# The shared expert's last batch placed behind the expert blocks

## What was changed

In both expert phases steps 9 to 11 of the shared expert (the last batch) are taken out of the front and placed behind the last block, and the last batch's sum is added to x between the mixing of batches 1 and 2 (second phase) or at the start of the attention (first phase). The router keeps its weights stationary: one set of logits is 8 x 512, saved to SBUF and turned back by TensorE transposes. The routing steps stand one to three steps earlier, all weight pieces are split by step 6, the gathers have 8 slots in place of 12, and the mixed rows are loaded and mixed in halves of a batch. Waits on the end of the shared expert now name `N_FRONT`.

```diff
-AT_LOGITS = {1: 1, 3: 2, 4: 3}
-N_SCORES, N_COUNT, N_PLACE, N_INVERT = 4, 6, 7, 9
-TAKES, PUTS = 12, 8
+AT_LOGITS = {1: 1, 2: 2, 3: 3}
+N_SCORES, N_COUNT, N_PLACE = 3, 5, 5
+N_FRONT = 9
+TAKES, PUTS = 8, 8
 FIRST_PIECES = 5
 STORE_AFTER = {6: 1, 7: 2, 8: 3}
-SPLIT_AFTER = {0: (5, 6), 1: (7, 8, 9), 2: (10, 11), 3: (12, 13), 9: (14, 15), 10: (16, 17, 18)}
+SPLIT_AFTER = {0: (5, 6), 1: (7, 8), 2: (9, 10), 3: (11, 12), 4: (13, 14), 5: (15, 16), 6: (17, 18)}
...
-        xn = [sb(f"xn{s}", [P, KD, 2 * S], F32R) for s in ("hi", "lo")]
+        xn = [sb(f"xn{s}", [P, 2, KD, S], F32R) for s in ("hi", "lo")]
...
+        logits_saved = sem("logits_saved")
+        logits_turned = sem("logits_turned")
...
+        def logits_of(c):
+
+            home = slot_b[:, :, :, :].rearrange("p a m q -> p (a m q)") if c < 2 else ids_flat[:, :]
+            return home[0:E, c % 2 * 2 * S:(c % 2 + 1) * 2 * S].bitcast(F32)
...
             at = j % TAKES * D
-            half = 2 * KD * S
-            tile, at = (xn[0], at) if at < half else (xn[1], at - half)
-            return tile[:, :, :].rearrange("p k c -> p (k c)")[:, at:at + D].bitcast(F32)
+            return xn[0][:, :, :, :].rearrange("p b k c -> p (b k c)")[:, at:at + D].bitcast(F32)
...
                 for c in range(1 if first else NCH):
-                    sp.dma_start(landing_of(c).rearrange("p (a b) -> p a b", b=2 * D),
-                                 mixed[c * 2 * S:(c + 1) * 2 * S, :].rearrange("(i p w) d -> p i (w d)", p=P, w=2))\
-                        .then_inc(mixed_loaded[c], 16)
+                    for h in range(2):
+                        own = slice(h * TT // 2, (h + 1) * TT // 2)
+                        sp.dma_start(landing_of(c).rearrange("p (a b) -> p a b", b=2 * D)[:, own, :],
+                                     mixed[(2 * c + h) * S:(2 * c + h + 1) * S, :]
+                                     .rearrange("(i p w) d -> p i (w d)", p=P, w=2)).then_inc(mixed_loaded[2 * c + h], 16)
...
-                for n in range(N3):
+                for n in range(N_FRONT):
                     split_hidden(n)
+                    if n == N_FRONT - 2:
+                        gather(0)
+                        gather(1)
                     for m in split_after(n):
                         split_piece(m)
-                    if n == N3 - 2:
-                        gather(0)
-                        gather(1)
                 for j in range(2, TAKES):
                     gather(j)
                 pool.wait_ge(put_done, 1)
...
                     scatter(j)
                     if j + TAKES < NB:
                         gather(j + TAKES)
+                for n in range(N_FRONT, N3):
+                    split_hidden(n)
...
+                def save_logits(c):
+                    act.wait_ge(logits_done, c + 1)
+                    nc.scalar.activation(logits_of(c), psum[0:E, BANK_LOG, :], ACT.Copy).then_inc(logits_saved, 1)
...
+                    if n == N_FRONT:
+                        act.wait_ge(bh_done, NB)
...
                 save_block(NB - 1)
+                for n in range(N_FRONT, N3):
+                    silu(n)
+                    split_hidden(n)
...
                 def logits(c):
                     pe.wait_ge(xlo_done, c * KD + KD)
+                    if c >= 1:
+                        pe.wait_ge(logits_saved, c)
+                    three_passes(pe, psum[0:E, BANK_LOG, :], [(wr[0][:, k, :], wr[1][:, k, :]) for k in range(KD)],
+                                 [(normal_of(c, 0, k), normal_of(c, 1, k)) for k in range(KD)], True, True)\
+                        .then_inc(logits_done, 1)
+
+                def turn_logits(c):
+                    pe.wait_ge(logits_saved, c + 1)
+                    if c == 0:
+                        pe.wait_ge(xlo_done, NCH * KD)
                     for i in range(TT):
-                        tok = slice(i * P, (i + 1) * P)
                         at = (c * TT + i) * E
-                        last = three_passes(pe, psum[:, BANK_LOG, at:at + E],
-                                            [(normal_of(c, 0, k)[:, tok], normal_of(c, 1, k)[:, tok]) for k in range(KD)],
-                                            [(wr[0][:, k, :], wr[1][:, k, :]) for k in range(KD)],
-                                            c == 0 and i == 0, c == NCH - 1 and i == TT - 1, skip=True)
-                    last.then_inc(logits_done, 1)
+                        last = pe.transpose(psum[:, BANK_PREP, at:at + E], logits_of(c)[:, i * P:(i + 1) * P], ident[0:E, 0:E])
+                    last.then_inc(logits_turned, 1)
...
-                        pe.wait_ge(sum_done, NCH)
+                        pe.wait_ge(sum_done, NCH - 1)
...
                 logits(0)
-                for n in range(N3):
+                for n in range(N_FRONT):
                     gate(n)
                     if n in AT_GATE:
                         turn_tokens(*AT_GATE[n])
+                    if n == N_COUNT:
+                        count()
+                    if n >= N_FRONT - 2:
+                        for g in range(2):
+                            invert(2 * (n - N_FRONT + 2) + g)
                     up(n)
                     if n in AT_UP:
                         turn_tokens(*AT_UP[n])
...
                         logits(AT_LOGITS[n])
                     if n >= LAG:
                         down(n - LAG)
-                    if n == N_COUNT:
-                        count()
-                    if n in (N_INVERT, N_INVERT + 1):
-                        for g in range(2):
-                            invert(2 * (n - N_INVERT) + g)
-                for n in range(N3 - LAG, N3):
+                    if n == N_SCORES:
+                        for c in range(NCH):
+                            turn_logits(c)
+                for n in range(N_FRONT - LAG, N_FRONT):
                     down(n)
-                    turn_taken(n - N3 + LAG)
+                    turn_taken(n - N_FRONT + LAG)
...
                 block_down(NB - 1, experts[NB - 1])
+                for n in range(N_FRONT, N3):
+                    gate(n)
+                    up(n)
+                    if n > N_FRONT:
+                        down(n - 1)
+                down(N3 - 1)
...
                 if first:
-                    for c in range(1, NCH):
+                    dve.wait_ge(x_loaded[1], 16)
+                normalise_start(dve, nc, x, TT, TT, 1, stats[:, TT:2 * TT, :], moments[:, :, TT:2 * TT],
+                                rstd[:, :, TT:2 * TT], TT, stats_done, moments_done, rstd_done)
+                normalise_finish(dve, nc, 1, rstd[:, :, TT:2 * TT], rstd_done)
+                apply(1)
+                if first:
+                    for c in range(2, NCH):
                         dve.wait_ge(x_loaded[c], 16)
-                normalise_start(dve, nc, x, TT, NT - TT, 1, stats[:, TT:, :], moments[:, :, TT:], rstd[:, :, TT:], TT,
-                                stats_done, moments_done, rstd_done)
-                normalise_finish(dve, nc, 1, rstd[:, :, TT:], rstd_done)
-                apply(1)
+                normalise_start(dve, nc, x, 2 * TT, NT - 2 * TT, 2, stats[:, 2 * TT:, :], moments[:, :, 2 * TT:],
+                                rstd[:, :, 2 * TT:], 2 * TT, stats_done, moments_done, rstd_done)
                 if first:
                     dve.wait_ge(consts_loaded, CONSTS)
                     dve.wait_ge(made, MADE + 2)
-                for n in range(N3):
+                for n in range(N_FRONT):
+                    if n == N_FRONT - 1:
+                        list_tokens()
+                    hidden(n)
+                    if n in AT_UP:
+                        split_tokens(*AT_UP[n])
+                    if n == 0:
+                        normalise_finish(dve, nc, 2, rstd[:, :, 2 * TT:], rstd_done)
                     if n < 2:
                         apply(n + 2)
-                    hidden(n)
-                    for at in (AT_UP, AT_GATE):
-                        m = n + (at is AT_GATE)
-                        if m in at:
-                            split_tokens(*at[m])
+                    if n + 1 in AT_GATE:
+                        split_tokens(*AT_GATE[n + 1])
                     if n >= LAG and (n - LAG) % NSH == NSH - 1:
                         add((n - LAG) // NSH)
                     if n == N_SCORES:
...
                     if n == N_SCORES + 1:
                         choose((1,))
                         weigh()
-                    if n == N_PLACE - 1:
+                    if n == N_PLACE:
                         place_tokens()
-                    if n == N_PLACE:
                         list_blocks()
                     if n == N_PLACE + 1:
                         mark_slots(0)
...
                         mark_slots(2)
                         mark_slots(3)
                         find_owners()
-                    if n == N_PLACE + 3:
-                        list_tokens()
-                add(NCH - 1)
```

(108 more changed lines are left out.)

## What the kernel has to compute

```python
x = x + 0.5 * ffn(layernorm(x))
x = x + attention(layernorm(x))      # 16 heads of 16, ALiBi bias, causal
x = x + 0.5 * ffn(layernorm(x))

def ffn(xf):                          # T = 2048 tokens
    scores = sigmoid(xf @ gate_w.T)                       # 8 experts
    topk_w, topk_idx = top_k(scores, 2)
    topk_w = topk_w / topk_w.sum() * 2.5
    shared = silu(xf @ shared_wg.T) * (xf @ shared_wu.T) @ shared_wd.T      # 352 hidden units
    h = silu(xf @ exp_wg[e].T) * (xf @ exp_wu[e].T)       # 176 hidden units, for each expert e
    routed = sum over the two chosen e of topk_w * (h @ exp_wd[e].T)
    return shared + routed
```

## The kernel as it stood

| | before |
|---|---|
| median of 3 executions | 731.69 us (725.74 to 732.40) |
| the profiled execution: its time, its span | 727.29 us, 725.5 us |
| its mean granted TensorE clock | 0.889 |
| TensorE matmul busy | 582.6 us, 80% |
| VectorE busy | 401.6 us, 55% |
| ScalarE busy | 293.0 us, 40% |
| GpSimd busy | 296.7 us, 41% |

### Its profile

The page is one execution under the profiler, slowest core; times in us unless marked ns, Lnnn a source line. Parts: engine busy times, 40 slices in busy tenths (PEclk is TensorE's granted clock), DMA queues, the critical chain, the costliest instruction groups (busy, mean ns, idle before and its releaser), DMA issues. The chain is left out here.

```text
span 725.5 us, 13171 instructions
## 1 busy us (share of the span) xinstructions
PE 582.6 (80%) x4618; PEld 469.6 (65%) x4618; DVE 401.6 (55%) x1016; ACT 293.0 (40%) x688; POOL 296.7 (41%) x295
## 2 busy tenths in 40 slices
PE   3899859999906569998898999976689968999950
PEld 2688749889804447566467666644568857999940
DVE  5726914554447397756774854703852763454527
ACT  3362315555402206525352652652344222555530
POOL 5463487777508532100200110000436277777730
PEclk9999969999957957999889999979598996999985
DMA  9431123353225896604640770000243003333338
GB/s 253 148 92 48 33 81 105 106 183 102 82 73 176 217 254 174 101 2 131 151 71 10 222 121 2 3 1 1 69 148 110 1 10 95 102 103 104 108 94 311
DMA packets 49710, 76.17 MB, mean 105 GB/s; under 512 B 7312, under 2 KB 29520, under 8 KB 49616
## 3 DMA queue, kind: packets, MB, share of 16 engines
q1 hardware_dynamic: 38448, 47.93, 22.6%
q0 software_dynamic: 10688, 27.28, 14.5%
q10 hardware_dynamic: 512, 0.13, 0.1%
HBM read 46.28 MB, written 29.10 MB: 104 GB/s over the span
## 5 line engine op out<-in xcount | busy, mean ns | idle before, releaser
L1715 DVE TENSOR_REDUCE peak<-psum 128x1 f32<-128x512 f32 x224 | 91.1, 483 | 25.4 <-PE psum L1438 24.8
L1425 PE MATMUL psum<-kx,qx 63*128 63x256 f32 (+2 forms) x256 | 88.8, 431 | 6.1 <-DMA qx<-extended_qk 4.4
L1438 PE MATMUL psum<-mask_b,ident_b 64*128 64x128 bf16 x1024 | 79.0, 237 | 0.0
L1180 POOL DMA_DIRECT2D qx<-extended_qk x16 | 9.4, 592 | 157.7 <-DMA extended_qk<-qklo 143.7
L1473 PE MATMUL psum<-qx,kx 64*128 64x512 f32 (+1 forms) x128 | 57.6, 485 | 15.7 <-DMA qx<-neg_peak 8.8
L1338 ACT ACTIVATE probs<-psum 128x896 f32<-128x896 f32 x64 | 58.8, 919 | 26.7 <-PE psum L1438 26.3
L1425 PEld LDWEIGHTS psum<-kx,qx 63*128 63x128 f32 x256 | 44.4, 209 | 15.9 <-issue 4.8
L1438 PEld LDWEIGHTS psum<-mask_b,ident_b 64*128 64x128 bf16 x1024 | 41.1, 103 | 19.5 <-issue 9.0
L120 PE MATMUL psum<-a_eguhi,a_xnlo 128*128 x156 | 49.2, 357 | 3.1 <-issue 1.8
L120 PE MATMUL psum<-b_eguhi,b_xnlo 128*128 x156 | 49.2, 357 | 3.0 <-DVE b_xnlo L951 1.7
L1560 PE MATMUL psum<-probs,vx 128*32 128x128 f32 (+3 forms) x512 | 42.6, 486 | 1.6 <-DVE peak L1715 1.0
(11 more groups left out here) (350 smaller groups left out, 1828.3 us busy)
## 6 DMA issues: line engine op xcount, KB each, us to landing
extended_qk<-qkhi SPq DMA_DIRECT2D x32, 256.0 KB, 5.9
kx<-extended_qk SPq DMA_DIRECT2D x16, 384.0 KB, 4.9
qx<-extended_qk POOLq DMA_DIRECT2D x16, 384.0 KB, 9.0
extended_qk<-qklo SPq DMA_DIRECT2D x16, 256.0 KB, 6.4
probs<-mixed SPq DMA_DIRECT2D x3, 1024.0 KB, 16.0
raw<-in_wg SPq DMA_DIRECT2D x16, 176.0 KB, 2.4
raw<-in_wu SPq DMA_DIRECT2D x16, 176.0 KB, 2.7
raw<-in_wd SPq DMA_DIRECT2D x16, 176.0 KB
```

The costliest lines, as they stand in the source:

```text
L1180: eng.dma_start(dst.bitcast(F32), extended_qk[b % 2, n, feats].rearrange("(h d) g c -> (d g) h c", d=HD))\
L1425: pe.matmul(psum[:, bank, col:col + keys], qx[q // 2 % 2][u][rows, j, i * P:(i + 1) * P], kx[q // 2 % 2][u][rows, j, 0:keys], start=col == ...
L1438: last[t] = pe.matmul(out, ident_b[half_of(t), h, :], mask_b[half_of(t), h, which, :], start=False, stop=h == 1, skip_group_check=True)
L1715: last = nc.vector.reduce_max(peak[:, at:at + 1], psum[:, ring[m % len(ring)], col:col + (i + 1) * P], AX_X)
```

## Expected

The prediction took each front to be bound by TensorE's chain of steps and summed 2 x (14 + 5 + 2 - 3) - 7 = 29 us at best, keeping about 23 from 729: 706 us, range 694 to 719.

## On the chip

New time over old: 1.0084, so slower.

| | before | after |
|---|---|---|
| median of 20 executions | 727.3 us | 731.15 us (725.49 to 737.89) |
| ratio to the kernel before | | 1.0084, 95% interval 1.0053 to 1.0115 |
| the profiled execution's span | 725.5 us | 732.0 us |
| TensorE matmul busy, GpSimd busy | 582.6, 296.7 us | 576.3, 307.1 us |

A forecast was written before the change was run, and what follows sets the result against it.

The forecast's parts named there:

- The move saves 14 us per front: Each front: taking out three shared-expert steps, 4.7 us each, shortens it by 14 us; they run behind the blocks instead.
- The routing chain costs 3 us per phase: Each front: scores at step 3, lists at step 8, five steps where it had six; 3 us of waits per phase.
- Splitting all weights by step 6 frees 5 us per front: End of each front: earlier weight splits free 5 us of the 7.7 us in which TensorE is idle.
- The tails lose 3 and 4 us: Behind the blocks: the moved steps do not fit whole; 3 us lost in the first tail, 4 in the second.
- Eight gather slots are enough at 3.6 us a block: Expert blocks: eight gather slots suffice at a block pace of 97.3 / 27 = 3.6 us.
- Stationary router weights save 2 us: Router in each front: keeping its weights stationary saves 2 us more per phase.
- The way it could end slower: Routing chain and GpSimd, not TensorE, set the fronts; only tails grow: 734 us; slower by over 1% had chance 0.03.

## Review

### Why the prediction was wrong

The prediction was 706 us, range 694 to 719; measured were 731.15 us, 0.8% slower than before and not 3% faster. The main cause: the fronts (each expert phase up to its first gather) hardly got shorter, 2.3 us in the second phase and not at all in the first. They lost 16 to 18 us of TensorE work each, but 14.5 us of waits in TensorE's queue took its place in the second front (0.6 us before), at the count of tokens per expert and at the four list passes, the products that make the list of token rows. With these two kinds of passes put behind the up and down products of their step, and nothing else altered, the kernel took 720.0 us, a ratio of 0.9913 (0.9869 to 0.9957). Even so it is 0.9% faster than before and not 3%: the placement explains 1.7 of the 4 points that the forecast missed by.

- *The move saves 14 us per front.* Mechanism right, size too large in this kernel: with the three steps put back into the front and all else as changed, the first block starts 9.1 and 10.5 us later than in the changed kernel, and the kernel took 740.9 us, ratio 1.0209 (1.0151 to 1.0267) where the changed one has 1.0084. The move is worth about 9 us net of the tails; it is the rest of the change that costs about 15 us.
- *The routing chain costs 3 us per phase.* The chain runs from the scores over the choice of experts and the count to the list of rows. This step failed: the waits for it were 14.5 us in the second front. I counted its steps (five for six) and not what stands in line behind it. The changed kernel puts the count and the lists between gate and up, so TensorE, which takes its instructions in order, stood still there although the up and down products behind could run. When they ran, behind a wait of 6.86 us, the granted clock was 0.50 and they took 5.1 us; the same kind of products took 2.8 us a dozen us earlier at a clock of 1.00. The stretch from the scores to the list of rows went from 32.9 us (558.1 to 591.0) to 42.3 (555.6 to 597.9).
- *Splitting all weights by step 6 frees 5 us per front.* This failed too. The splits did leave the end of the second front, where the first gather had begun 6.3 us after the list was ready; now the list itself came last, and GpSimd waited 1.9 us for it. And they came to stand beside VectorE's choice of experts and its marking of the slots, where the engines held each other up: VectorE's operations of 0.29 us took 1.22 to 2.54 us, and GpSimd's of 1.3 us took 2.0. With the splits of the last ten pieces taken off GpSimd, whose low parts are then not computed, the changed kernel took 719.25 us, ratio 0.9894 (0.9836 to 0.9952), VectorE's operations took 0.29 us again, and the fronts were 6.7 and 5.3 us shorter. The Trainium skill, SBUF — State Buffer, "Who interferes with whom", says that "A DVE instruction with two SBUF inputs contends with a GpSimd instruction that reads SBUF". The traces agree: in the same stretch the reduction with one input kept its 0.28 us. This cause and the placement of the passes share the same waits, and no run took both away, so their gains are not to be added.
- *The tails lose 3 and 4 us.* Nearly right in size, 2.7 and 5.4 us, but for other reasons. It was to be because gate and up of the last step end 14.5 us after the blocks; in the second tail they ended 9.2 us after the last scatter was issued, and that part fitted. What cost time is again GpSimd against VectorE. The low part of the last hidden tile took GpSimd 5.12 us, not 1.3, since it could not run while VectorE mixed; VectorE then idled 4.14 us for it. Made by VectorE instead, it took the idle time away and 2.9 us off the tail. In the first tail 2.3 of the 2.7 us are a longer gap from VectorE's last instruction to the attention's start, 2.65 us in all six profiled kernels with steps behind the blocks, 0.38 us in the two without. The trace puts it down to TensorE's sequencer and says no more, so the cause stays open.
- *Eight gather slots are enough at 3.6 us a block.* The pace was misread. The kernel has 39 blocks, not the 27 that this document says ahead of the result (27 was one group of the gathers); a block takes 2.5 us, and a gather and a scatter together hold GpSimd for 2 x 1.28 = 2.56 us. So GpSimd's queue is as tight as TensorE. With 8 slots it idled 4.74 us in the first phase before its first scatter, where 12 slots gave it gathers to issue, and that phase's blocks took 2.4 us longer; the second's took 0.1 us longer. But in the kernel whose VectorE makes the last low part of the second tail, and whose first phase is the same code, that idle time was 2.19 us and the first phase's blocks took 104.86 us, as with 12 slots (104.85). So what the slots cost lies between nothing and 2.4 us; they alone were not tried.
- *Stationary router weights save 2 us.* Not tried by itself. The time to the low part of step 4 hardly changed (54.8 and 54.5 us from the second phase's start); TensorE waited 9.2 us for VectorE's token tiles in that front, 2.3 us before. No run varied this, so how much of the miss it explains stays open.

The way it could end slower was named: the routing chain and GpSimd set the fronts, only the tails grow, 734 us. That is near to what happened, at 731: the fronts gave back 2.2 us together and the tails took 8.1. Slower by over 1% was given a chance of 0.03 and within 1%, where the measured time fell, 0.05, because I priced the chain by its number of steps.

### What to carry to other kernels

When work is taken out of a stretch, ask which chain is next, and lay that chain out with its durations and with its place in each in-order queue. A wait between two ready products holds up all that stands behind it; behind those products the same wait is partly free, here for about 12 us of 731. Keep GpSimd's elementwise work with SBUF inputs away from VectorE's small two-input operations on a critical chain, and avoid a wait for GpSimd's result behind a run of such VectorE operations.

### What the runs showed of the hardware

GpSimd's subtraction got no turn in the gaps between back-to-back VectorE instructions with two inputs in SBUF: it took 5.12 and 8.29 us in place of 1.3, and both times it ended 1.11 us after VectorE's run. The Trainium skill, SBUF — State Buffer, "SBUF: two separate sides", has whichever instruction starts first hold the shared ports "for the whole instruction"; here GpSimd was held off over a run of instructions, and the measurement decides. The other way round, VectorE operations of 0.29 us took 1.22 to 1.27 us beside GpSimd's subtractions of 1.3 to 1.7 us, and one took 2.54; in the second front four of them in a row each ended 0.15 to 0.18 us after the end of a subtraction.

In the changed kernel's second front TensorE's granted clock was 1.00 from 555.0 to 560.9 us, ahead of a wait of 6.86 us, and 0.50 from 567.8 to 574.0, behind it. A 128x512 product took 0.39 us at the first and 0.63 us at the second.
